# An unused tile of 704 bytes between the tiles of a graph-attention and expert kernel

**Trace summary.** One profiled execution on the slowest core, in us unless ns is written; L12 is line 12 of the kernel. 1 busy time (PEld: TensorE's weight loads), 2 busy tenths in 40 slices (PEclk: granted clock), 3 DMA queues, 4 the chain that ended last, 5 costly groups with the idle time before them and its releaser, 6 DMA issues.

```text
span 942.3 us, 14971 instructions
## 1 busy us (share of the span) xinstructions
PE 936.9 (99%) x5298; PEld 841.3 (89%) x5298; DVE 701.8 (74%) x1317; ACT 507.4 (54%) x854; POOL 7.3 (1%) x26
## 2 busy tenths in 40 slices
PE   9999999999999999999999999999999999999998
PEld 8899988888888888888888888888888888888887
DVE  8998876777667767677776777776777767786774
ACT  8874755455454554545545555555455554555542
POOL 1000100000000000000000000000000000000000
PEclk9999999999999999999999999999999999999999
DMA  6200273322223222222222322222222222222302
GB/s 170 59 1 1 68 177 90 90 69 73 84 90 90 71 72 80 89 89 71 74 78 89 89 76 73 73 89 89 83 71 69 89 89 85 71 68 90 90 24 55
DMA packets 54431, 74.12 MB, mean 79 GB/s; under 512 B 2604, under 2 KB 35878, under 8 KB 54274
## 3 DMA queue, kind: packets, MB, share of 16 engines
q1 hardware_dynamic: 54339, 73.65, 26.4%
q10 hardware_dynamic: 60, 0.05, 0.0%
HBM read 72.41 MB, written 1.28 MB: 78 GB/s over the span
## 4 chain that ended last, share of the span: by engine, by line
PE 95%; DVE 3%; issue 1%; ACT 0%; DVEq 0%
PE y_ps L1151 16%; PE y_ps L1153 16%; PE y_ps L1152 16%; PE r_ps L1151 14%; PE r_ps L1153 14%; PE r_ps L1152 14%; PE y_ps L1168 3%; PE y_ps L1261 1%; DVE oh_src L722 1%; PE r_ps L1162 0%; DVE count L751 0%; DVE oh_dst L726 0%; PE r_ps L1214 0%; DVE count L744 0%; DVE ex_lin L866 0%
## 5 line engine op out<-in xcount | busy, mean ns | idle before, releaser
L1151 PE MATMUL y_ps<-w_hi,h_hi 128*125 128x512 f32 x640 | 253.0, 395 | 0.0
L1153 PE MATMUL y_ps<-w_hi,h_lo 128*125 128x512 f32 x640 | 252.0, 394 | 0.0
L1152 PE MATMUL y_ps<-w_lo,h_hi 128*125 128x512 f32 x640 | 251.8, 393 | 0.0
L987 DVE TENSOR_TENSOR h_lo<-g,h_hi 128x314 fp32r<-128x314 f32 x190 | 112.8, 594 | 139.8 <-ACT h_hi L563 139.7
L1153 PEld LDWEIGHTS y_ps<-w_hi,h_lo 128*125 128x125 f32 x640 | 118.6, 185 | 30.3
L1152 PEld LDWEIGHTS y_ps<-w_lo,h_hi 128*125 128x125 f32 x640 | 118.9, 186 | 9.2
L1151 PEld LDWEIGHTS y_ps<-w_hi,h_hi 128*125 128x125 f32 x640 | 118.6, 185 | 9.3
L1153 PE MATMUL r_ps<-s_hi,wt_lo 128*128 128x314 f32 x372 | 114.6, 308 | 0.0
L1151 PE MATMUL r_ps<-s_hi,wt_hi 128*128 128x314 f32 x372 | 114.2, 307 | 0.0
L1152 PE MATMUL r_ps<-s_lo,wt_hi 128*128 128x314 f32 x372 | 114.0, 307 | 0.0
L596 ACT ACTIVATE wt_hi<-t_raw 128x1024 fp32r<-128x1024 f32 x62 | 65.8, 1061 | 87.6 <-DVE t_raw L1010 87.6
(11 more groups left out here) (190 smaller groups left out, 1597.8 us busy)
## 6 DMA issues: line engine op xcount, KB each, us to landing
w_raw<-in_w SPq DMA_DIRECT2D x128, 512.0 KB, 3.7
b_all<-in_b SPq DMA_DIRECT2D x1, 1920.0 KB
acc<-in_x SPq DMA_DIRECT2D x1, 1200.0 KB
xt_raw<-in_w_gnn SPq DMA_DIRECT2D x1, 1024.0 KB, 11.5
out_x<-acc SPq DMA_DIRECT2D x4, 240.0 KB
xn<-in_a_vec SPq DMA_DIRECT2D x2, 240.0 KB
xn<-in_b_w SPq DMA_DIRECT2D x1, 240.0 KB
out_x<-acc SPq DMA_DIRECT2D x2, 120.0 KB
```

The lines of the kernel that those rows point to most:

```text
L987: dve.tensor_tensor(h_lo[q % 2][:, tile, cols], g[:, tile, cols], h_hi[q % 2][:, tile, cols].bitcast(F32), ALU.subtract).then_inc(h_ready, 1)
L1151: pe.matmul(out_ap, lhs[0], rhs[0], start=start, stop=False, skip_group_check=onto)
L1152: pe.matmul(out_ap, lhs[0], rhs[1], start=False, stop=False, skip_group_check=onto)
L1153: return pe.matmul(out_ap, lhs[1], rhs[0], start=False, stop=stop, skip_group_check=onto)
```

**Old kernel.**

- median of 3 runs: 944.1 us (943.97 to 944.11)
- profiled execution: 944.15 us, its span 942.3 us
- PE busy: 936.9 us (99%)
- PEld busy: 841.3 us (89%)
- DVE busy: 701.8 us (74%)
- ACT busy: 507.4 us (54%)
- chain that ended last: PE 95%, DVE 3%, issue 1%
- granted clock of TensorE: 1.0 over the span

**Computes.**

```python
# 625 tokens of 512 features; 10000 edges; 8 leaf experts of width 2048
h = layernorm(x) @ W + b_w                         # 625x512
e = leaky_relu((h @ a[:512])[dst] + (h @ a[512:])[src] + b_a, 0.2)
alpha = exp(e) / segment_sum(exp(e), dst)[dst]
x = x + segment_sum(alpha[:, None] * h[src], dst)

n = layernorm(x)
p = leaf_probs(n, rw, rb)                          # 625x8: a tree of 7 sigmoids
h = gelu(einsum('nd,edh->neh', n, w1) + b1)        # 8 experts, 512 -> 2048
y = einsum('neh,ehd->ned', h, w2) + b2             # 2048 -> 512
x = x + einsum('ned,ne->nd', y, p)
```

**Change tried.** A tile `gap` of 176 fp32 numbers, 704 bytes in each partition, is allocated after `ones`. No instruction reads or writes it. 704 is 5.5 times 128, so every tile that is allocated later starts 704 bytes higher: those that stood 64 bytes past a multiple of 128 now stand at one, and the few at a multiple (`s_lo`, `h_lo0`) now stand 64 bytes past it. The tiles allocated earlier, `acc`, `xn`, `xt_raw`, `xt_hi` and `xt_lo` among them, stay where they are. The instructions and their order are the same.

```diff
 CONSTS = 7
+GAP = 176
 CHUNKS = [min(STEP, EC - STEP * i) for i in range(sum(GROUPS))]
...
         ones = sb(ctx, "ones", [P, 512], F16)
+        gap = sb(ctx, "gap", [P, GAP])
         part_lo = sb(ctx, "part_lo", [TB, NB, 7])
```

**Estimate beforehand.** The prediction took TensorE, busy for all 130 us of a loop stretch, to set the time: 719 matmuls at 181 ns each, changed by 0 ns each, leave 944.0 us, with a range from 939 to 946 us.

**Outcome.** The kernel needs nearly the same time, 0.2% less.

The kernel with the gap takes 942.17 us (median of 19 runs, 941.70 to 942.61) against 943.97 us before (19 runs, 943.61 to 944.45; the 944.1 us further up is the median of three of them): a ratio of 0.998, 95% interval 0.9974 to 0.9987, or 1.8 us. The profiled execution's span is 940.4 us, before 942.3 us. PE is still busy for 934.8 us (99%), 2.1 us less; DVE (701.6), ACT (507.6) and the granted clock (1.0) stand where they stood.

What follows compares the result with a forecast made beforehand.

Steps and rivals of the forecast that it cites:

- No change, 944.0 us: Whole kernel: forecast time 944.0 us, with chance 0.57 of landing within 0.2% of the time before.
- TensorE alone sets the time: Expert loop: TensorE busy all 130 us of a stretch, VectorE 95, ScalarE 67; other work has 35 us of slack.
- Contention with the other engines and the transfers isn't what makes the distances: Output matmuls: 0.23 us apart in the loop and at the end, so no contention that new addresses could relieve.
- A change of 0 ns for each matmul: Loop matmuls: r_ps matmuls with xt_hi or xt_lo moving both take 0.15 us, so new addresses change each by 0 ns.
- The sum: Expert loop: 719 matmuls in 130 us are 181 ns each; a change of 0 ns each leaves 944 us.
- Outputs that lose 5 ns each by alignment and would give back 10 us: Output matmuls, 30 of 72 per step: 1920 losing 5 ns each give 934 us; faster by over 0.2%: chance 0.25.
- The way to slower: Some 3800 loop matmuls take 2 ns more each, 7.6 us, giving 951.7 us; slower by over 0.2%: chance 0.18.

**Why the prediction was close, and where it failed.**

**The cause.** The 1.8 us come from the place of the loop's tiles (weights, token sums and hidden values, all allocated behind the gap) against xt_hi and xt_lo, the token operands that the gap leaves where they were. The starts of TensorE's matmuls form a fixed pattern of distances, and the new place draws another one, in which a step of 72 matmuls is 30 ns shorter (13053.3 to 13023.3 ns; times 62 steps, 1.9 us). With the 704 bytes ahead of xt_hi, so that xt_hi and xt_lo moved along with everything behind them, the kernel took 944.03 us and had the old pattern, though the loop's tiles lay at the same multiples of 128 as in the change. With xt_hi and xt_lo moved by 64 bytes and the loop's tiles by 256, so that these stayed 64 past a multiple of 128, it took 942.13 us. With the 704 bytes only ahead of the tiles behind w2_raw it took 942.17 us, the whole gain; with the transfers' landing tiles alone where the change puts them, 943.82 us.

**No change, 944.0 us: off by 1.8 us.** The forecast gave most weight to a time within 0.2%; the kernel came out 0.19% faster, inside the range of 939 to 946 us. That is in part luck: the effect of addresses that the forecast put at nothing is there, and is small; the interval of the gain, 0.13% to 0.26%, reaches past the 0.2%.

**TensorE alone sets the time: right.** It is busy for all of a stretch of 130 us of the loop before and after, and nothing that the gap did to transfers mattered. With nearly all weight transfers cut away the kernel took 943.84 us without the gap and 942.07 us with it.

**Contention with the other engines and the transfers isn't what makes the distances: right, as far as the runs show.** The forecast took this from the 0.23 us between output matmuls in the loop and near the end, where ScalarE and most of VectorE are idle. By itself that shows little, for in ns the outputs of the loop are 224 to 241 apart. The runs show more: every distance repeats to within 1 ns over 58 steps, though in 7 of them ScalarE's Gelu and VectorE's work behind it start 0.4 to 0.8 us later against the matmuls. VectorE's making of `wt_lo`, which starts within 5 ns of the same time in every step, is not tested by this. With nearly all weight transfers cut away a step took the same 13053.3 ns. The Trainium skill, SBUF — State Buffer, section "SBUF: two separate sides", says that accesses by DMA and by compute engines can't contend. The runs agree for TensorE: 13053.3 ns for a step at a DMA share of 0.27 and at 0.00.

**A change of 0 ns for each matmul: this is the step that failed.** The forecast read it from two matmuls side by side, one with xt_hi moving, 64 bytes past a multiple of 128, and one with xt_lo, at one, both 0.15 us ahead of the next. The reading failed twice. It looked at one operand at a time, whereas what counts is where operands lie against one another, and xt_hi and xt_lo keep their own offsets in the change; and a view with two decimals can't show 30 ns in 72 matmuls, 0.4 ns for one. The sum then lacked a term of 62 x 30 ns. In the trace's ns the two were 145 and 146 ahead of the next, but the six equal matmuls from there on 145, 146, 145, 148, 147 and 141: equal matmuls at unequal distances were there to see, hidden by the last digit.

**Outputs that lose 5 ns each by alignment and would give back 10 us: right in direction, not in mechanism.** The output matmuls did give most, 19.6 of the 30 ns, but 0.65 ns for one, and some became slower. They have no operand in xt and their own operands moved together, so no alignment of theirs to one another changed; that they changed through the matmuls around them is a guess that no run tried by itself.

**The way to slower, the loop's tiles standing badly against the unmoved xt tiles: it named what counts** and had the sign wrong. Its price of 2 ns for each of 3800 matmuls, 7.6 us, was too high and lay outside the forecast's own range: with the loop's tiles moved against xt by 32, 64 and 192 bytes a step took 13050.0, 13036.6 and 13023.3 ns, and the kernel before had the longest, 13053.3 ns.

**Not settled:** how the chip makes the pattern, and which of the loop's tiles matter against xt, for they were moved together. One guess is that TensorE's reads of moving operands and of weights get in each other's way, since weight loads are busy for 116 of 130 us under the matmuls; no run here shows it or took one of them away. That the step time repeats at 256 bytes rests on two pairs of offsets: 0 and 768 bytes, and 192 and 704.

**What to carry to other kernels.**

When TensorE never idles, its time is the sum of the distances from one matmul's start to the next, and in this kernel these depend on where its operands lie against one another in memory. An unused tile between tiles that are allocated early and tiles of the loop was worth up to 0.2% here; it has to be tried at several sizes, for neither the sign nor the best size followed from multiples of 128. Before time is put down to something that runs at the same places of a loop, such as a transfer, take that away once: sorting the matmuls by it sorts them by place.

**What was not expected of the hardware.**

- Equal matmuls in one loop step are 137 to 154 ns apart (128x314) by their place in the step, and each place repeats to within 1 ns over 58 steps, in 7 of which ScalarE and VectorE start much of their work 0.4 to 0.8 us later. Averaged over those steps, the distances before and after are whole multiples of 0.833 ns to within 0.1 ns: 141.7, 142.5, 146.8, 149.1 ns for the first four of every second step before.
- The pattern reaches matmuls whose own operands all moved together: 117 of 144 distances change by over 0.4 ns, 41 of them behind the 48 matmuls with `s_hi` or `s_lo` moving, yet for one step the 24 with s change by 0.4 ns in sum.
- Cutting the weight transfers to one partition, from 0.27 of the DMA engines' time to 0.00, changed the kernel by nothing that could be measured (ratio 1.0000, 0.9991 to 1.0009).
